# Cross-attention: where the last keys, their exponential and the turned maxima live

### What is the reference?

```python
def _mha(q, k, v):                       # q: (32, 56, 256); k = v = context: (32, 1500, 256); 16 heads of 16
    ...
    scores = jnp.einsum('bhqd,bhkd->bhqk', qh, kh) / math.sqrt(hd)
    qi = jnp.arange(Sq)[:, None] + (Sk - Sq)
    ki = jnp.arange(Sk)[None, :]
    scores = jnp.where((ki <= qi)[None, None], scores, -10000.0)
    attn = jax.nn.softmax(scores, axis=-1)
    out = jnp.einsum('bhqk,bhkd->bhqd', attn, vh)
    return out.transpose(0, 2, 1, 3).reshape(B, Sq, D)
...
x = _layernorm(x + _L0_attn_ref(x, ...))            # self-attention over 56 positions, rotary
x = _layernorm(x + _L0_xattn_ref(x, ctx_2048, ctx_2048))   # the part that the change touches
x = _layernorm(x + _L0_ffn_ref(x, ...))             # 8 experts as low-rank updates, top 2
```

### What does the change do?

The last tile of keys leaves the step's score banks. Its scores for both head pairs go into columns 224 to 447 of bank 7, one pair at g = 0 behind the value products and one at g = 1 in the middle of `keys`. VectorE masks it at g = 1; two small shifts follow at the end of g = 1 and in g = 2; ScalarE takes a small exponential of its own, ahead of that of step g = 1, and TensorE waits for it ahead of the value products of g = 2, which now stand behind `shift`. The transposed maxima also go to bank 7, as a rounded matmul with an identity, at the end of steps 5 and 11; they leave the ring of three banks. The probabilities have six buffers in place of four.

```diff
@@ -475,7 +475,7 @@
 
 HR = 2 * 2 * NU
 LEAD = 3
-MU = (4, HR - 2)
+MU = (5, HR - 1)
 FIN = 6
 RING1 = 3
 NB = GR - 1
@@ -503,8 +503,6 @@
     units = []
     for par in range(2):
         for h in range(HR):
-            if h in MU:
-                units.append((par, h, "m"))
             if (par, h) == (0, FIN):
                 units.append((par, h, "f"))
             units += [(par, h, 0), (par, h, 1)]
@@ -533,13 +531,15 @@
 
         cX = sb("ctx_ones", [KT, 2, NT, H, 2 * DH])
         qbd = sb("qbd", [P, 2, KD, 2, T])
-        pT = sb("probsT", [KT, 4, 2, RG * PR])
+        pT = sb("probsT", [KT, 6, 2, RG * PR])
+        pL = sb("probsT_last", [KT, 2, PG, PR])
         mx = sb("mx2", [PR, NP, NU + 2])
         junk = sb("junk", [PR, PG, TAIL])
         nm = sb("nm2", [PR, RG])
         nh = sb("nm_split", [PR, P], F32R)
         mT = sb("mT", [P, KD, PR], F32R)
         sel = sb("sel32", [P, KT], F32R)
+        one = sb("ident_rounded", [PR, PR], F32R)
         fill = sb("fill", [P, 1])
         seen = sb("seen", [P, 1])
         unit = sb("unit", [P, 1])
@@ -557,10 +557,12 @@
         s_mx, s_nm, s_hi, s_lo = sem("unit_max"), sem("nm_ready"), sem("nm_high"), sem("nm_low")
         s_mp, s_mT = sem("m_turned"), sem("mT_ready")
         s_st, s_tm, s_ma, s_ex = sem("last_keys_scored"), sem("last_keys_masked"), sem("shifted"), sem("exp_ready")
+        s_sl, s_el = sem("last_keys_shifted"), sem("last_keys_exp")
         s_pv, s_aT, s_at = sem("attended"), sem("aT_ready"), sem("attended_turned")
         s_rd, s_y0, s_y, s_bn, s_ag = sem("rden2_ready"), sem("y0_ready"), sem("y2_ready"), sem("bn2"), sem("ag2")
         s_va, s_pw, s_x2 = sem("va2_ready"), sem("rstd2_ready"), sem("x2_ready")
         UB, O = 4, 7
+        LAST = 2 * PG * T
 
         with nc.Block() as block:
             @block.sync
@@ -664,9 +666,7 @@
                     if back == 0 and m < begun:
                         return UB + n % RING1
                     par, h, kind = UNITS[m]
-                    if kind == "m":
-                        pe.wait_ge(s_mT, (i - back) * 4 + par * 2 + MU.index(h) + 2)
-                    elif kind == "f":
+                    if kind == "f":
                         pe.wait_ge(s_y0, i - back)
                     else:
                         pe.wait_ge(s_mx, (i - back) * 2 * maxima(HR) + maxima(job(par, h)[0], kind + 1))
@@ -688,11 +688,11 @@
                                      cT[rows, npar, k, u * UN:(u + 1) * UN], start=True, stop=True
                                      ).then_inc(s_u[j], 1)
 
-                def turn_max(i, par, h, first=False, begun=0):
-
-                    bank = bank_free(i, (par, h, "m"), first, begun)
+                def turn_max(i, par, h):
+
                     pe.wait_ge(s_lo, i * 4 + par * 2 + MU.index(h) + 2)
-                    nc.tensor.transpose(ps[:, bank, 0:PR], nh[:].bitcast(F32), cst[0:PR, 0:PR]).then_inc(s_mp, 1)
+                    nc.tensor.matmul(ps[:, O, LAST:LAST + PR], nh[:], one[:], start=True, stop=True,
+                                     skip_group_check=True).then_inc(s_mp, 1)
 
                 def finish(i, bank):
 
@@ -702,13 +702,13 @@
                                                    aT[:, slot, :, :].rearrange("p b n -> p (b n)"), C("ident"))
                     last.then_inc(s_at, 1)
 
-                def keys(i, par, h):
+                def keys(i, par, h, tiles):
 
                     k, rr, g = half_round(h)
-                    if not (isinstance(i, int) and i == 0 and par == 0 and h < 2):
+                    if tiles[0] == 0 and not (isinstance(i, int) and i == 0 and par == 0 and h < 2):
 
                         pe.wait_ge(s_ex, i * 2 * HR + par * HR + h - 1)
-                    for t in range(4):
+                    for t in tiles:
                         for j in range(PG):
                             rows = slice(32 * (PG * rr + j), 32 * (PG * rr + j) + 32)
                             at = (g * 4 + t) * KT
@@ -716,65 +716,115 @@
                                 ps[0:KT, 2 * (h % 2) + j, t * PR:(t + 1) * PR], cT[rows, par, k, at:at + KT],
                                 qbd[rows, par, k, :, :].rearrange("p h n -> p (h n)"), start=(t == 0), stop=False,
                                 skip_group_check=True)
-                            if g == NU - 1 and t == 3:
-                                last.then_inc(s_st, 1)
+
+                def last_keys(i, par, h, j):
+
+                    k, rr, _ = half_round(h)
+                    n = i * 8 + par * 4 + h // NU
+                    begin = isinstance(i, int) and n == 0
+                    if j == 0 and h in (0, 2 * NU):
+                        pe.wait_ge(s_mT, i * 4 + par * 2 + k + 1)
+                    if j == 0 and not begin:
+                        pe.wait_ge(s_el, n)
+                    if j == 1:
+
+                        pe.wait_ge(s_st, n * 2 + 1)
+                    rows = slice(32 * (PG * rr + j), 32 * (PG * rr + j) + 32)
+                    nc.tensor.matmul(ps[0:KT, O, LAST + j * PR:LAST + (j + 1) * PR],
+                                     cT[rows, par, k, (NT - 1) * KT:NT * KT],
+                                     qbd[rows, par, k, :, :].rearrange("p h n -> p (h n)"),
+                                     start=(begin and j == 0), stop=False, skip_group_check=True).then_inc(s_st, 1)
+
+                def shift_last(i, par, h, j):
+
+                    k, rr, _ = half_round(h)
+                    n = i * 8 + par * 4 + h // NU
+                    if j == 0:
+                        pe.wait_ge(s_tm, n + 1)
+                    else:
+
+                        pe.wait_ge(s_sl, n * 2 + 1)
+                    rows = slice(32 * (PG * rr + j), 32 * (PG * rr + j) + 32)
+                    nc.tensor.matmul(ps[0:KT, O, LAST + j * PR:LAST + (j + 1) * PR], sel[rows, :], mT[rows, k, :],
+                                     start=False, stop=True, skip_group_check=True).then_inc(s_sl, 1)
 
                 def shift(i, par, h):
 
                     k, rr, g = half_round(h)
+                    tiles = RG if g < NU - 1 else RG - 1
                     if g == 0 and rr == 0:
                         pe.wait_ge(s_mT, i * 4 + par * 2 + k + 1)
-                    if g == NU - 1:
-                        pe.wait_ge(s_tm, i * 8 + par * 4 + h // NU + 1)
                     for j in range(PG):
                         rows = slice(32 * (PG * rr + j), 32 * (PG * rr + j) + 32)
-                        nc.tensor.matmul(ps[0:KT, 2 * (h % 2) + j, 0:RG * PR], sel[rows, :],
-                                         mT[rows, k:k + 1, :].to_broadcast([32, RG, PR]), start=False, stop=True,
+                        nc.tensor.matmul(ps[0:KT, 2 * (h % 2) + j, 0:tiles * PR], sel[rows, :],
+                                         mT[rows, k:k + 1, :].to_broadcast([32, tiles, PR]), start=False, stop=True,
                                          skip_group_check=True).then_inc(s_ma, 1)
 
                 def values(i, par, h):
 
                     k, rr, g = half_round(h)
                     pe.wait_ge(s_ex, i * 2 * HR + par * HR + h + 1)
+                    if g == NU - 1:
+                        pe.wait_ge(s_el, i * 8 + par * 4 + h // NU + 1)
                     if h < NU:
                         pe.wait_ge(s_cx, (i * 2 + par) * 2 * PIECES + (g + 1) * 2 * PIECES // NU)
+                    if g == 0 and rr == 1 and (i, par, k) != (NB, 1, KD - 1):
+                        pe.wait_ge(s_mT, i * 4 + par * 2 + k + 2)
                     if h == 0 and not (isinstance(i, int) and i == 0 and par == 0):
                         pe.wait_ge(s_aT, i * 2 + par)
                     for t in range(4):
                         for c in range(RG):
+                            p, at = (pL[:, h // NU % 2], 0) if g * 4 + t == NT - 1 else (pT[:, h % 6], t * PR)
                             w = cX[:, par, g * 4 + t, 2 * (RG * k + PG * rr) + c, :]
                             last = nc.tensor.matmul(
                                 ps[32 * c:32 * c + 32, O, (2 * k + rr) * T:(2 * k + rr + 1) * T], w,
-                                pT[:, h % 4, c // 2, t * PR + c % 2 * T:t * PR + (c % 2 + 1) * T],
+                                p[:, c // 2, at + c % 2 * T:at + (c % 2 + 1) * T],
                                 start=(g == 0 and t == 0), stop=(g == NU - 1 and t == 3), skip_group_check=True)
                     last.then_inc(s_pv, 1)
+
+                def older(i, par, h, back, first):
+                    if h >= back:
+                        values(i, par, h - back)
+                    elif not (first and par == 0):
+                        values(i - 1 + par, 1 - par, HR + h - back)
 
                 def body(i, first, last_body):
                     for par in range(2):
                         for h in range(HR):
-                            if h in MU and not (last_body and par == 1 and h == MU[1]):
-                                turn_max(i, par, h, first)
```

(69 more changed lines are left out.)

### What does the profiler show before the change?

The page is one execution under the profiler, slowest core; times in us unless marked ns, Lnnn a source line. Parts: engine busy times, 40 slices in busy tenths (PEclk is TensorE's granted clock), DMA queues, the critical chain, the costliest instruction groups (busy, mean ns, idle before and its releaser), DMA issues. The chain is left out here.

```text
span 1423.2 us, 53389 instructions
## 1 busy us (share of the span) xinstructions
PE 1291.4 (91%) x23132; PEld 898.1 (63%) x23132; DVE 811.5 (57%) x2118; ACT 487.7 (34%) x716; POOL 396.2 (28%) x838
## 2 busy tenths in 40 slices
PE   5576749999999999999999999999998799999997
PEld 2344435777777777777777777777777644545443
DVE  1577745666666666666667666676665212232323
ACT  2133321444444444444444444444443322121210
POOL 0645432211311222221231222113111044343433
PEclk9777775999999999999999999999998899999999
DMA  7300001334343343343344334344344000000000
GB/s 222 101 0 0 0 0 42 98 105 122 113 120 112 113 129 93 125 125 101 116 120 119 103 123 121 96 129 120 105 140 84 2 1 0 1 14 1 13 0 27
DMA packets 72124, 112.41 MB, mean 79 GB/s; under 512 B 8828, under 2 KB 62332, under 8 KB 71932
## 3 DMA queue, kind: packets, MB, share of 16 engines
q1 hardware_dynamic: 71932, 109.39, 25.9%
HBM read 107.55 MB, written 1.84 MB: 77 GB/s over the span
## 5 line engine op out<-in xcount | busy, mean ns | idle before, releaser
L803 DVE TENSOR_REDUCE mx<-ps 112x1 f32<-112x500 f32 (+1 forms) x768 | 489.4, 652 | 202.6 <-PE ps L686 200.9
L686 PE MATMUL ps<-ctxT,qbd 32*112 32x500 f32 x1536 | 581.7, 635 | 20.4 <-POOL ctx_ones L645 8.3
L909 ACT ACTIVATE probsT<-ps 125x896 f32<-125x896 f32 x384 | 352.2, 917 | 470.5 <-PE ps L731 465.0
L715 PE MATMUL ps<-qbd,ctxT 32*125 32x112 f32 x6144 | 435.9, 281 | 0.5 <-issue 0.5
L715 PEld LDWEIGHTS ps<-qbd,ctxT 32*125 32x125 f32 x6144 | 377.1, 187 | 3.0 <-issue 1.4
L686 PEld LDWEIGHTS ps<-ctxT,qbd 32*112 32x112 f32 x1536 | 185.6, 175 | 159.6 <-DVE mx L803 85.1
L746 PE MATMUL ps<-probsT,ctx_ones 125*32 125x56 f32 x12288 | 207.4, 216 | 3.1 <-issue 2.9
L746 PEld LDWEIGHTS ps<-probsT,ctx_ones 125*32 125x32 f32 x12288 | 168.6, 111 | 31.9 <-issue 4.4
L731 PE MATMUL ps<-mT,sel 32*125 32x448 f32 x768 | 179.1, 462 | 1.1 <-DVE ps L824 0.7
L1343 DVE TENSOR_TENSOR gated<-silu,ps 128x448 f32<-128x448 f32 x48 | 29.7, 618 | 181.0 <-ACT silu L1249 181.0
L602 POOL TENSOR_TENSOR nm_split<-nm,unit 112x4 fp32r<-112x4 f32 x64 | 13.3, 207 | 399.3 <-DVE nm L814 397.9
(11 more groups left out here) (132 smaller groups left out, 1133.3 us busy)
## 6 DMA issues: line engine op xcount, KB each, us to landing
ctxT<-in_ctxT SPq DMA_DIRECT2D x64, 750.0 KB, 7.0
ctxN<-in_ctx SPq DMA_DIRECT2D x32, 1500.0 KB
xT<-in_xT SPq DMA_DIRECT2D x1, 1792.0 KB, 9.2
X<-in_x SPq DMA_DIRECT2D x2, 896.0 KB
out<-out_rows SPq DMA_DIRECT2D x32, 56.0 KB
w<-in_w13T SPq DMA_DIRECT2D x1, 1536.0 KB, 8.0
b<-in_b13T SPq DMA_DIRECT2D x8, 96.0 KB, 8.0
w<-in_w2T SPq DMA_DIRECT2D x1, 768.0 KB, 9.6
```

Of the source, the lines that this page charges most:

```text
L686: nc.tensor.matmul(ps[0:PR, bank, 0:UN], qbd[rows, npar, k, :, :].rearrange("p h n -> p (h n)"), cT[rows, npar, k, u * UN:(u + 1) * UN], s ...
L715: last = nc.tensor.matmul(ps[0:KT, 2 * (h % 2) + j, t * PR:(t + 1) * PR], cT[rows, par, k, at:at + KT], qbd[rows, par, k, :, :].rearrange( ...
L803: nc.vector.reduce_max(mx[:, p, u:u + 1], ps[0:PR, bank, 0:free], AX.X).then_inc(s_mx, 1)
L909: nc.scalar.activation(pT[:, h % 4, :, :], ps[0:KT, bank:bank + 2, 0:RG * PR], ACT.Exp).then_inc(s_ex, 1)
```

### How fast was the old version?

| What | Before |
|---|---|
| Median of three runs | 1415.24 us (1413.89 to 1420.2) |
| The profiled execution's own time | 1425.01 us |
| Its span in the profile | 1423.2 us |
| TensorE busy (matmul) | 1291.4 us, 91% |
| TensorE weight loads | 898.1 us, 63% |
| VectorE busy | 811.5 us, 57% |
| ScalarE busy | 487.7 us, 34% |
| GpSimd busy | 396.2 us, 28% |
| Granted TensorE clock, mean | 0.946 |

### What did the forecast say?

TensorE was taken as the busy engine in cross-attention, partly waiting in its queue. Per half round, 0.55 and 0.15 us saved less 0.4 us added gave net 0.3 us, 38 us over 128: 1377 us, range 1345 to 1418 us.

### Faster or slower?

The edit cost 5.9% of the run time.

| | Before | After |
|---|---|---|
| Median | 1416.04 us (1413.89 to 1420.2, 4 runs) | 1500.18 us (1491.24 to 1510.21, 4 runs) |
| Ratio | 1 | 1.0591 (95% interval 1.0554 to 1.0628) |
| Span of the profiled execution | 1423.2 us | 1508.4 us |

The account below looks back on a forecast made before the run.

Parts of the forecast that it names:

- Mask at g = 1 frees the units' banks: Cross-attention: g = 2 reductions end earlier, next half round's units find banks free; 0.55 of 1.16 us waiting saved a half round.
- VectorE would mostly be waiting for units at g = 1 anyway: Mask moved to g = 1, where VectorE would mostly wait for units; its idle time before was 0.69 us a half round.
- The turned maxima bring 0.15 us a half round: One turned maximum every second half round costs 0.41 us and a ring place; moving it saves about 0.15 us each half round.
- Added products 0.4 us a half round: Two small shifts and last-key products running alone, four products at most 0.28 us each if exposed; together 0.4 us a half round.
- ScalarE has room for the small exponential.: ScalarE in cross-attention has room for the added small exponential; no cost was given for it.
- the way to the other side: Chain from last keys to value products stalls TensorE at each link: 0.9 us a half round, about 1440 us; slower 0.18.
- The clock: TensorE in cross-attention before the change: busy 194.37 of 200 us at the full clock; no term for a clock change.

### Why was the prediction wrong?

The prediction was 1377 us, 38 us faster; the kernel became 84 us slower, 1500.18 us. The main cause is the handoff of the last keys in the bank of the value products (bank 7 of PSUM): TensorE waits there for VectorE's mask and for ScalarE's small exponential. With the turned maxima moved alone, the kernel took 1377.86 us; the last keys' part added 122 us to that. With TensorE waiting neither for the small exponential nor for the mask, the whole change took 1391.87 us, so taking the two waits out gave back 108 of the 122 us; what is left of that part, all its added products among it, costs 14 us.

Without the wait for the small exponential alone, in the order of the change, it took 1420.96 us (79 us less); with the mask written early alone, by moving the second last-key product to the end of g = 0, 1440.47 us (60 us less). The two savings overlap, as they add to 139 us. That the turned maxima alone came to the forecast's 1377 us is chance: the forecast split its 38 us otherwise, and put the last keys' part at 0.15 us gained a half round, where it lost 0.96 us (122 us over 128 half rounds).

| Kernel | Undisturbed pass, us | Its difference to before, x 16 | Median against the kernel before the change, us | Remainder, us |
|---|---|---|---|---|
| the change | 57.20 | +44 | +84 | 40 |
| no wait for the small exponential | 54.03 | -7 | +1 | 8 |
| mask early | 54.54 | +1 | +21 | 20 |
| both waits gone | 52.66 | -29 | -28 | 1 |
| turned maxima alone | 51.71 | -44 | -42 | 2 |

The pass is eight half rounds between disturbances, in one profile of each kernel. A half round is four heads in three steps, g = 0, 1 and 2; a unit is a score product of 112 x 500 for the maxima, which VectorE reduces.

Point by point:

- Mask at g = 1 frees the units' banks; 0.55 us of waits saved in a half round. The idle time ahead of the units' weight loads did fall, from 1.16 to 0.49 us (85.0 us in 73 half rounds, 32.6 us in 67), so the direction was right. But TensorE stood elsewhere instead, 0.50 us for the mask and 0.64 us for the small exponential, and may have come later to the units as well. With both waits out this idle time was 0.65 us (49.1 us in 76 half rounds), with the turned maxima moved alone 0.99 us (76.5 us in 77): that leaves some 0.34 us for the earlier mask, not 0.55.
- VectorE would mostly be waiting for units at g = 1 anyway, so that the mask is free there. Wrong: its idle time ahead of the mask rose from 0.69 to 0.86 us a half round, and TensorE stood behind the mask, which before lay under the value products. With the second last-key product moved to the end of g = 0 that wait is gone from the list.
- The turned maxima bring 0.15 us a half round. Right in direction, too small: alone they brought 42 us, 0.33 us for each of 128 half rounds. That is 0.65 us for each of 64 turned maxima, more than the whole 0.41 us of product and wait that I had read for one, of which I counted a part. The rows before held a better price: the weight loads of the turned maxima, not the matmul records that I used, waited 13.4 us in 36, or 0.37 us each, for VectorE, and the two half rounds that I quoted, 6.88 us with a turned maximum and 6.16 us without, lie 0.72 us apart. With the maxima moved alone, that wait is gone and the half rounds of 6.88 us take 6.16 us. How much of this is their place in the ring of three banks was not isolated.
- Added products 0.4 us a half round. As a net the runs show less: both waits gone against turned maxima alone is 52.66 - 51.71 = 0.95 us a pass, 0.12 us a half round, and that is net of what the earlier mask gained; if the whole 0.34 us above came back as time, the products cost 0.46 us by estimate, so this size is not refuted.
- "ScalarE has room for the small exponential." This is the step that failed: it put the handoff at nothing. It is true of ScalarE's busy time (78.64 of 200 us) and says nothing of the chain: the kernel keeps TensorE out of bank 7 while ScalarE reads it, so the 0.36 us of the small exponential and the handoffs on both sides lie on TensorE's path. In one half round the value products came 1.56 us after the second small shift, and TensorE stood idle for the last 0.39 us of it. The prediction named this chain as the way to the other side, but at 0.9 us a half round, or 1440 us: the undisturbed order alone comes to 1460 us (1416 + 44), and the clock was in neither sum.
- The clock. It was 1.00 through cross-attention before, and I took it as given. After, its mean was 0.94 to 0.99 in four stretches of 200 us, some 28 us of clock by estimate, and another 11.4 us were gaps without a releaser; together they come near the 40 us that the undisturbed order leaves open. With both waits gone the clock was 1.00 again and the remainder was 1 us.

The wait itself follows from where the data was put. The Trainium skill, "PSUM — Partial Sum Buffer", section "PSUM bank collisions raise a hardware error", says that two engines may not touch the same bank on the same 32 partitions at once, even at different columns, and that the guard must go by bank and not by address. No run here lets two engines meet in a bank; what the trace shows is the price of the guard, the 0.64 us a half round that the weight loads of the value products waited for a reader of other columns. Taking the wait out with the exponential still reading bank 7 was not tried.

What stays open: whether the gaps of up to 2.4 us in TensorE's stream have a cause in the change. From 260 to 1060 us they add to 12 us in each of the two kernels that wait for the small exponential (the change, and the mask written early), to nothing and 1 us in the two that do not, to 8.7 us with the turned maxima alone, of which one of 4.1 us stands at the end of cross-attention, and to 1.2 us before. Each is one profile. How the 40 us divide between gaps and clock was not separated either. With the mask written early, each of the four falls of the clock came behind such a gap; without the wait for the small exponential the clock fell as often with no gap.

### What carries over to other kernels?

Where engines are kept apart by bank, as here, the free half of a bank is only free for the engine that already works there: before data for another engine is put into it, count the handoffs at which the bank's busy engine must stand aside, each with what is still queued ahead of it. An engine's spare busy time does not show whether a new operation of it is hidden; ask what the bottleneck engine may do while it runs, and move the producer far enough ahead. And when one change has two parts, price and run them apart: here one part gained 42 us and the other lost 122 us.

### What did the runs show of the hardware?

- TensorE's clock fell without a long stop. In the profile after, it went from 2.4 to 1.2 GHz at 617 us (granted 1.00, then 0.50) behind waits of 0.60, 0.33 and 0.47 us within the 5 us ahead of it, with no gap without a releaser there; other falls came right behind such a gap (1.23 us ahead of 438.88 us, 1.85 us ahead of 631.12 us). The Trainium skill, "TensorE: Matmul & The Clock Gate", section "A second HAM failure mode: psum-queue depth-cycling", describes short idle times between groups of matmuls that let the clock swing between half and full; this trace agrees, with means of 0.94 to 0.99 where waits of under 1 us recur in each half round, and 1.00 where they are taken out. Longer gaps are not needed for it: without the wait for the small exponential TensorE's matmul rows had no gap without a releaser from 260 to 1060 us, and the granted clock still fell to 0.50 near 423, 532, 641 and 860 us.
- Taking waits out was worth more than the undisturbed order shows. With both out that order became 16 x 4.54 = 73 us shorter and the kernel 108 us, and the granted clock was 1.00 in place of 0.94 to 0.99.
- A small product's result reached ScalarE only 0.06 us after the end of the 500-column unit ahead of it in TensorE's order (607.56 to 607.62 us), 1.15 us after the small product's own record began. This is read from the trace; no run isolated it, and in the half rounds at 514 and 557 us it was 0.14 to 0.15 us after that end and 1.23 us after the record's begin.
- A rounded 112 x 112 matmul with an identity took no less in the records than the float32 transpose it replaced: 321 against 286 ns.
